# Row maxima of an attention search from 2048-column batches in four row tiles, with two score banks

### Which function is being tuned?

```python
def _causal_attention(Q, K, V):
    scores = jnp.einsum('bhqd,bhkd->bhqk', Q, K) / jnp.sqrt(D)
    scores = jnp.where(causal, scores, -jnp.inf)
    probs = jax.nn.softmax(scores, axis=-1)
    return jnp.einsum('bhqk,bhkd->bhqd', probs, V)
# x: (1, 4096, 512) f32, 16 heads of 32; xn = _layernorm(x)
# Qf, Kf: projections of xn, 24 standard and 8 low features a head, weighted by w_std, w_rec
return x + einsum('btc,oc->bto', attention(Qf, Kf, V), W_proj) + ffn(xn)
# ffn: 512 -> 1536 gate and up, silu, 1536 -> 512, weights cast to float8_e4m3fn
```

### Which lines change?

Row maxima of full chunks (512 keys that lie wholly before the queries) are taken from the leading halves alone. Four copies of them are loaded to the four groups of 32 partitions, and one batch is four matmuls of 32 rows by 128 columns, 512 keys wide, each in a row tile and a PSUM bank of its own; one maximum reads 2048 columns of four banks and writes four row blocks. A head has 28 such batches, two for the remaining pairs of blocks below the diagonal, and four for the diagonal, which keep all halves. One set of four search banks is used in the loop (a second one, the banks of scores and outputs, for the first head). The scores have two banks in place of three. Batches stand at the end of a slot, behind its product, and begin in slots 3 to 66 of the 72: most two slots apart, eight times one, twice three. The copies of the following head are loaded once the last batch that reads them is done.

```diff
--- before.py
+++ after.py
@@ -627,38 +627,38 @@
-CHUNK_BLOCKS = QT // P
-
-
-def max_chunks():
-    chunks = []
-    for r in range(NB):
-        paired = r // 2 * 2
-        for j in range(0, paired, CHUNK_BLOCKS):
-            chunks.append(([r], j, min(CHUNK_BLOCKS, paired - j), True))
-        if r % (2 * TB) == 2 * TB - 2:
-            chunks.append((list(range(r - 2 * TB + 2, r + 1, 2)), None, 1, False))
-        if r % TB == TB - 1:
-            chunks.append(([r - 2, r], None, 2, False))
-    return chunks
+GROUPS = NB // TB
+HALF_GROUPS = GROUPS // 2
+
+
+def search_batches():
+    early, late = range(HALF_GROUPS), range(HALF_GROUPS, GROUPS)
+    rows = lambda groups: [("rows", g, j) for g in groups for j in range(g)]
+    return rows(early) + [("rest", 0, None)] + rows(late) + [("rest", 1, None)] \
+        + [("diag", g, None) for g in range(NB // (2 * TB))]
 PAIRS = score_pairs()
-CHUNKS = max_chunks()
+BATCHES = search_batches()
 NPAIR = len(PAIRS)
 NIT = 2 * NPAIR
 in_halves = lambda n: n % 3 != 0
 splits_before = lambda n: sum(1 for m in range(n) if in_halves(m))
 NSPLIT = splits_before(NIT)
-NCHUNK = len(CHUNKS)
+NBATCH = len(BATCHES)
 EARLY_Q = T - QT
 EARLY_K = T // 2
-LATE_CHUNK = min(c for c in range(NCHUNK) if CHUNKS[c][0][-1] * P >= EARLY_K)
-BANKS = 3
-MAXIMA = NB // CHUNK_BLOCKS + 1
+LATE_BATCH = BATCHES.index(("rows", HALF_GROUPS, 0))
+DIAG_BATCH = BATCHES.index(("diag", 0, None))
+BANKS = 2
+TILES = P // D
+REST = GROUPS - 1
+DIAG = GROUPS
+MAXIMA = GROUPS + 1
+COPIES = 2 * 16
 FIRST_SLOT = 3
-LAST_SLOT = NPAIR - 6
+LAST_SLOT = NPAIR - 5
 PV_LAG = 3
 OUT_LAG = 1
 NP_BUF = 6
@@ -675,25 +675,23 @@
     return sum(st[3] for st in PAIRS[n % NPAIR][1])
-def chunk_slots():
-
-    blocks_of = lambda chunk: len(chunk[0]) * chunk[2]
+def batch_slots():
+
     span = [width_of(n) if FIRST_SLOT <= n < LAST_SLOT else 0 for n in range(NPAIR)]
-    total, done, slot, slots = sum(blocks_of(c) for c in CHUNKS), 0, FIRST_SLOT, []
-    for chunk in CHUNKS:
-        while (done + blocks_of(chunk) / 2) * sum(span) >= total * sum(span[:slot + 1]) and slot < LAST_SLOT - 1:
+    slot, slots = FIRST_SLOT, []
+    for c in range(NBATCH):
+        while (c + 0.5) * sum(span) >= NBATCH * sum(span[:slot + 1]) and slot < LAST_SLOT - 1:
             slot += 1
         slots.append(slot)
-        done += blocks_of(chunk)
     return slots
-CHUNK_SLOT = chunk_slots()
-
-
-def chunks_at(slot):
-
-    return [c for c in range(NCHUNK) if CHUNK_SLOT[c] == slot]
+BATCH_SLOT = batch_slots()
+
+
+def batches_at(slot):
+
+    return [c for c in range(NBATCH) if BATCH_SLOT[c] == slot]
 EARLY = H - 2
@@ -759,9 +757,12 @@
         parts = sb("parts", [P, RING, 4, QT], F32)
         early_sums = parts[0:EARLY * SPREAD, 0, 0:2, :]
         attn_part = sb("attn_part", [P, 2, 2, CC, QT], F16)
-        scores = [ctx.enter_context(nc.psum_tensor(f"scores{n}", [P, QT], F32)) for n in range(BANKS)]
-        search = [ctx.enter_context(nc.psum_tensor(f"search{n}", [P, QT], F32)) for n in range(BANKS)]
-        out_ps = [ctx.enter_context(nc.psum_tensor(f"out_ps{n}", [P, QT], F32)) for n in (0, 1)]
+        q_rep, k_rep = (attn_part[:, m, :, :, :].rearrange("p k c q -> p (k c q)") for m in (0, 1))
+        search_ps = ctx.enter_context(nc.psum_tensor("search", [P, TILES, QT], F32))
+        other_ps = ctx.enter_context(nc.psum_tensor("scores_out", [P, 2 * BANKS, QT], F32))
+        search = [search_ps[:, n, :] for n in range(TILES)]
+        scores = [other_ps[:, n, :] for n in range(BANKS)]
+        out_ps = [other_ps[:, BANKS + n, :] for n in (0, 1)]
         probs_high = probs[:, :, :].rearrange("p b q -> p (b q)").bitcast(BF16)\
             .rearrange("p (b q two) -> p b q two", b=NP_BUF, two=2)
@@ -769,6 +770,8 @@
         early_loaded = [sem("early_loaded0"), sem("early_loaded1")]
         late_loaded = [sem("late_loaded0"), sem("late_loaded1")]
         v_loaded = [sem("v_loaded0"), sem("v_loaded1")]
+        rep_early = sem("rep_early")
+        rep_late = sem("rep_late")
         shift_loaded = [sem("shift_loaded0"), sem("shift_loaded1")]
         scores_ready = sem("scores_ready")
         exp_done = sem("exp_done")
@@ -806,57 +809,75 @@
         block = ctx.enter_context(nc.Block())
-        def bank_of(base, c):
-
-            banks = search + scores if base is first else search
-            return banks[c % len(banks)]
+        def search_set(base, c):
+
+            return other_ps if base is first and c % 2 else search_ps
         def pe_search(pe, base, b, c):
-            rows, j, blocks, paired = CHUNKS[c]
-            bank = bank_of(base, c)
+            kind, g, j = BATCHES[c]
+            banks = search_set(base, c)
             if c == 0:
-                pe.wait_ge(early_loaded[b], base["loads"][b])
+                pe.wait_ge(rep_early, base["copies"])
                 if base is not first:
                     pe.wait_ge(shift_ready, base["head"])
-            if c == LATE_CHUNK:
+            if c == LATE_BATCH:
+                pe.wait_ge(rep_late, base["copies"])
+            if c == DIAG_BATCH:
+                pe.wait_ge(early_loaded[b], base["loads"][b])
                 pe.wait_ge(late_loaded[b], base["loads"][b])
-            before = c - (2 * BANKS if base is first else BANKS)
-            if before >= 0:
-                pe.wait_ge(search_used, base["chunk"] + (before + 1))
-            if paired:
-                r = rows[0]
-                for h in HALVES:
-                    mm = nc.tensor.matmul(bank[h:h + 2 * D, 0:blocks * P],
-                                          q_sb[b][0:ROWS, r * P + h:r * P + h + 2 * D],
-                                          k_sb[b][0:ROWS, j * P:(j + blocks) * P], start=True, stop=True)
+            used = c - 1 if base is first else c
+            if used > 0:
+                pe.wait_ge(search_used, base["chunk"] + used)
+            if kind == "rows":
+                for x in range(TILES):
+                    tile, r = slice(x * D, (x + 1) * D), g * TB + x
+                    mm = nc.tensor.matmul(banks[:, x, :], q_rep[tile, r * P:(r + 1) * P],
+                                          k_rep[tile, j * QT:(j + 1) * QT], start=True, stop=True)
+            elif kind == "rest":
+                for y in (0, 1):
+                    for x in range(TILES):
+                        tile, r = slice(x * D, (x + 1) * D), (g * HALF_GROUPS + x) * TB
+                        mm = nc.tensor.matmul(banks[:, x, y * 2 * P:(y + 1) * 2 * P],
+                                              q_rep[tile, (r + 2 + y) * P:(r + 3 + y) * P],
+                                              k_rep[tile, r * P:(r + 2) * P], start=True, stop=True)
             else:
-                width = blocks * P
-                for x, r in enumerate(rows):
-                    for h in HALVES:
-                        nc.tensor.matmul(bank[h:h + 2 * D, x * width:(x + 1) * width],
-                                         q_sb[b][0:ROWS, r * P + h:r * P + h + 2 * D],
-                                         k_sb[b][0:ROWS, (r + 1) * P - width:(r + 1) * P],
-                                         start=True, stop=False)
-                    for h in HALVES:
-                        mm = nc.tensor.matmul(bank[h:h + 2 * D, (x + 1) * width - P:(x + 1) * width],
-                                              keep["ident16"][:, h:h + 2 * D], keep["mask_qk"][:, :],
-                                              start=False, stop=True)
+                first_row = g * 2 * TB
+                for bank, rows, blocks in ((0, (0, 2, 4, 6), 1), (1, (1, 3), 2), (2, (5, 7), 2)):
+                    width = blocks * P
+                    for x, at in enumerate(rows):
+                        r = first_row + at
+                        for h in HALVES:
+                            nc.tensor.matmul(banks[h:h + 2 * D, bank, x * width:(x + 1) * width],
+                                             q_sb[b][0:ROWS, r * P + h:r * P + h + 2 * D],
+                                             k_sb[b][0:ROWS, (r + 1) * P - width:(r + 1) * P],
+                                             start=True, stop=False)
+                        for h in HALVES:
+                            mm = nc.tensor.matmul(banks[h:h + 2 * D, bank, (x + 1) * width - P:(x + 1) * width],
+                                                  keep["ident16"][:, h:h + 2 * D], keep["mask_qk"][:, :],
+                                                  start=False, stop=True)
             mm.then_inc(search_ready, 1)
         def dve_search(dve, base, c):
-            rows, j, blocks, paired = CHUNKS[c]
-            bank = bank_of(base, c)
+            kind, g, j = BATCHES[c]
+            banks = search_set(base, c)
             dve.wait_ge(search_ready, base["chunk"] + (c + 1))
-            if paired:
-                ins = nc.vector.reduce_max(row_max[:, rows[0], j // CHUNK_BLOCKS:j // CHUNK_BLOCKS + 1],
```

(48 more changed lines are left out.)

### What did one profiled run look like?

One profiled execution on the slowest core, in us unless ns is written; L12 is line 12 of the kernel. 1 busy time (PEld: TensorE's weight loads), 2 busy tenths in 40 slices (PEclk: granted clock), 3 DMA queues, 4 the chain that ended last, 5 costly groups with the idle time before them and its releaser, 6 DMA issues.

```text
span 2955.5 us, 65153 instructions
## 1 busy us (share of the span) xinstructions
PE 2748.9 (93%) x21913; PEld 1753.7 (59%) x21936; DVE 1802.2 (61%) x2920; ACT 1497.5 (51%) x2830; POOL 1393.7 (47%) x846
## 2 busy tenths in 40 slices
PE   4899999999979999999999999999999999996785
PEld 1344444444424876777777778678677677773232
DVE  6633333333368876876877778678678677782543
ACT  4422222222302666666676666666666666764332
POOL 1000000000012776776777677677677677775443
PEclk9999999999966999999999999999999999998888
DMA  7211001100140112021121121120111211203443
GB/s 270 75 58 57 21 36 57 57 28 28 57 86 9 28 50 53 25 53 50 26 57 30 44 59 31 45 53 27 51 47 28 57 31 43 64 19 104 146 126 115
DMA packets 144873, 170.09 MB, mean 58 GB/s; under 512 B 75980, under 2 KB 93900, under 8 KB 144540
## 3 DMA queue, kind: packets, MB, share of 16 engines
q1 hardware_dynamic: 139628, 152.99, 17.8%
q10 hardware_dynamic: 4912, 12.87, 1.4%
HBM read 89.94 MB, written 75.76 MB: 56 GB/s over the span
## 4 chain that ended last, share of the span: by engine, by line
PE 58%; issue 5%; DVE 3%; POOL 3%; DMA 1%; ACT 1%; SPq 0%; POOLq 0%; ACTq 0%
PE out_ps L1016 15%; PE scores L975 14%; PE search L829 14%; PE out_ps L1004 10%; DVE row_max L851 3%; POOL probs_low L930 2%; PE search L836 2%; PE search L1062 1%; PE search L841 1%; POOL parts L951 1%; PE scores L980 1%; PE out_ps L998 1%; DMA parts<-inverse_scratch 0%; ACT probs L1166 0%; DVE v_parts L1111 0%
## 5 line engine op out<-in xcount | busy, mean ns | idle before, releaser
L930 POOL TENSOR_TENSOR probs_low<-probs 128x1024 f16<-128x1024 f32 (+2 forms) x768 | 1296.4, 1703 | 605.0 <-ACT probs L1166 540.2
L1166 ACT ACTIVATE probs<-scores 128x512 f32<-128x512 f32 (+3 forms) x2304 | 1173.7, 561 | 717.7 <-PE scores L975 476.2
L851 DVE TENSOR_REDUCE row_max<-search 128x1 f32<-128x512 f32 (+1 forms) x1983 | 1193.9, 651 | 370.2 <-PE search L829 362.3
L975 PE MATMUL scores<-q_sb,k_sb 97*64 97x512 f16 (+3 forms) x4608 | 1056.6, 366 | 61.1 <-ACT probs L1166 39.3
L829 PE MATMUL search<-k_sb,q_sb 96*64 96x512 f16 (+1 forms) x3966 | 905.6, 376 | 18.2 <-POOL v_parts L915 12.9
L975 PEld LDWEIGHTS scores<-q_sb,k_sb 97*64 97x64 f16 x4608 | 431.4, 110 | 250.6 <-ACT probs L1166 81.0
L1016 PE MATMUL out_ps<-probs,v_parts 128*64 128x512 bf16 (+3 forms) x3072 | 560.3, 365 | 0.0
L829 PEld LDWEIGHTS search<-k_sb,q_sb 96*64 96x64 f16 x3966 | 386.5, 111 | 142.8 <-DVE row_max L851 35.5
L1004 PE MATMUL out_ps<-probs,v_sb 128*64 128x512 f32 (+1 forms) x1536 | 462.2, 593 | 0.0
L1016 PE MATMUL out_ps<-probs_low,v_parts 128*64 128x512 f16 (+3 forms) x1536 | 394.6, 354 | 0.0
L909 POOL MEMSET k_sb<- 1x4096 f16 x2 | 7.0, 3507 | 739.4 <-POOLq L51 739.3
(11 more groups left out here) (134 smaller groups left out, 1843.9 us busy)
## 6 DMA issues: line engine op xcount, KB each, us to landing
out_scratch<-out_sb SPq DMA_DIRECT2D x120, 256.0 KB
qk_scratch<-qk_part SPq DMA_DIRECT2D x128, 128.0 KB, 2.0
v_scratch<-v_rows SPq DMA_DIRECT2D x32, 512.0 KB, 2.6
v_sb<-v_scratch SPq DMA_DIRECT2D x16, 1024.0 KB, 11.1
parts<-out_scratch SPq DMA_DIRECT2D x32, 512.0 KB
k_sb<-qk_scratch SPq DMA_DIRECT2D x96, 128.0 KB, 2.6
q_sb<-qk_scratch SPq DMA_DIRECT2D x48, 224.0 KB, 3.9
x_sb<-in_x SPq DMA_DIRECT2D x8, 1024.0 KB, 14.3
```

Source lines behind the costliest of these rows:

```text
L851: ins = nc.vector.reduce_max(row_max[:, rows[0], j // CHUNK_BLOCKS:j // CHUNK_BLOCKS + 1], bank[:, 0:blocks * P], AX.X)
L930: nc.gpsimd.tensor_tensor(probs_low[:, buf, 0:width], probs[:, n % NP_BUF, 0:width], probs_high[:, n % NP_BUF, 0:width, 1], ALU.subtract)\
L975: mm = nc.tensor.matmul(bank[h:h + 2 * D, 0:width], k_sb[s][0:ROWS + 1, j * P + h:j * P + h + 2 * D], q_sb[s][0:ROWS + 1, i * QT + q0:(i + ...
L1166: nc.scalar.activation(probs[:, n % NP_BUF, col:col + width], scores[m % BANKS][:, 0:width], ACT.Exp, scale=EXP_SCALE).then_inc(exp_done, 1)
```

### How fast was the old version?

| what | value |
|---|---|
| time, median of 3 runs | 2956.17 us (2950.15 to 2957.05) |
| profiled execution, its own time | 2957.36 us |
| its span | 2955.5 us |
| busy over the span | PE 93%, VectorE 61%, ScalarE 51%, GpSimd 47% |
| from 1170 to 2700 us (1530 us of the head loop) | PE 1490.19, VectorE 1115.24, ScalarE 1018.20, GpSimd 1084.22 us busy; granted clock 0.99 |
| from 200 to 980 us | PE 744.67 us busy; granted clock 0.93 |
| from 2750 to 2955 us | PE 143.07 us busy; granted clock 0.85 |

### What was expected?

It took the handovers of one search-bank set and two score banks to bound the head loop: fifteen heads at +3.5 us (+52 us) and about 10 us for the last, 2956 + 62 = 3018 us; predicted 3015 us, 8 in 10 between 2885 and 3110.

### Faster or slower?

New time over old: 1.106, so slower.

The changed kernel takes 3267.18 us, median of 4 runs (3259.74 to 3269.64), against 2953.57 us for the kernel before (median of 4): a ratio of 1.106, 95% interval 1.103 to 1.108, 314 us more. The forecast was 3015 us, 2885 to 3110.

What follows compares the result with a forecast made beforehand.

Steps and rivals of the forecast that it cites:

- two serial handovers: In the head loop, between TensorE and its banks' readers: one set of search banks and two score banks would eat the saving.
- 119 us a head: Head loop: 110 us for the 34 batches plus 10 to 12 us for slots without, less some overlap.
- 1.45 us for every slot: Two score banks: score latency, both exponentials and the return were estimated to give 1.45 us a slot.
- 3.25 us for two slots and a batch: Head loop: two slots and a batch together take about 3.25 us; a single-slot gap takes 3.1 us.
- cycle in 3.1 us: Single search set: maximum 2.28 us, 0.65 us from matmul start to reader, some 0.15 us back, so 3.1 us a batch.
- strongest way to the other side: Handovers 0.3 us shorter, batch cycle 2.8 us, a head 111 us, kernel near 2900 us; faster overall was given 0.33.
- the second score step: With two score banks, a slot's second score step must wait for the exponential of the slot before.
- About 19 us a head: TensorE's search: about 128 chunk pairs become 28 batches and two small ones, 19 us less if four tiles stream together.
- About equal: The first head's search is VectorE's before and after, so its time stays about equal.
- The 10 us forecast for the last head: The last head, without a search, was to lose about 10 us to the two score banks.
- Idle time: TensorE's clock, shown at 0.6 where it idles much: more idle time in the loop could only add time.

### Why was the prediction right in direction and wrong in size?

**Main cause.** The kernel became slower by 314 us, and about 230 of them are one thing: the new loads of copies. They bring 2 MB a head in a form whose outermost dimension is four, ran on a quarter of the 16 DMA engines (share 0.25, four packets under way at once) and took some 28 us, from their issue to the landing of the row behind them. The 8 KB shift row was issued 10.8 us after them in the same queue and landed in 16.4 us (median) in place of 1.9. TensorE, which cannot start the next head without it, waited 195.4 us in 15 heads. It then worked its first products on the 1.2 GHz clock (0.67 and 0.86 us became 1.28 and 1.68), which is the likely home of the rest, some 2 us a head. With the same bytes in the same queue written as loads of 32 partitions the kernel took 3036.8 us. The Trainium skill ("DMA: Bandwidth & Descriptors", Why a DMA increments its semaphore by 16 and not by 1) says that the number of engines is the largest, up to 16, that divides the slowest dimension of both sides: four against 128 partitions gives four, 32 gives 16. The shares 0.25 and 1.02 agree.

**The step that failed: the terms of the sum.** The prediction priced two serial handovers between TensorE and the engines that empty its banks, and had no term for the new DMA traffic. It was to be priced from the queue: what is issued ahead of the shift row, how far ahead, and on how many engines. The missing term measured 15.1 us a head: with all heads searched on the data of the first and no copies loaded in the loop, the kernel took 3041.4 us against 3267.2.

**What it did price nearly held, in part by luck.** It forecast 119 us a head and 3018 us by its sum; without copies a head took 121.4 us and the kernel 3041 us. As a loss against before that is 6.0 us a head where 3.5 were forecast. The direction was right for these reasons too, but they are only 82 to 87 of the 314 us (with the copies loaded by 32 partitions, and without copies). The luck lies in the parts of the sum. It took 1.45 us for every slot, a figure that its own parts don't give (0.65 of latency and two exponentials of 0.596 are 1.84 us already), and 3.25 us for two slots and a batch. In the kernel without copies a full-width slot with no search in it took 1.18 us (median), about the time of its two exponentials back to back, and one with search 2.01 us: 3.19 us together. One part was too long and the other too short.

**One set of search banks.** A batch was said to cycle in 3.1 us. The maximum was sized well, 2.28 against 2.29 us, but the handover measured 0.45 and 0.06 us in place of 0.65 and 0.15: the cycle is 2.80 us, the value of the prediction's own strongest way to the other side. That way gave 111 us a head and did not come, because the 34 slots of a head that hold search took 2.06 us on average. Halving the maxima gave back 6.0 us a head, nearly all of it in those slots (70.2 to 64.6 us a head; the 38 others took 51.5 us in both).

**Two score banks.** The prediction had the second score step wait for the exponential of the slot before. That wait was the right mechanism, and its size depends on what stands beside it. In the kernel before, two banks in place of three cost 1.8 us a head; beside the fast search, without copies and with half maxima, a third bank saved 9.1 us a head (115.4 to 106.3), three quarters of it in the slots that hold search (64.6 to 57.7 us a head).

**Where TensorE's saving went.** About 19 us a head were to be saved if four row tiles stream together. They do (four matmuls in 0.39 us). Copies, long maxima and the missing score bank cost 14.7, 6.0 and 9.1 us a head, as kernels without copies, then with half maxima, then with a third score bank took them away one after another; only then does a head take 106.3 us, 9.1 less than before. That last kernel searches three row blocks of four and takes the maxima of two, so it bounds what this form can give and is no version of it. A further part of the 19 us is lost around the batches, which the prediction left out. In that kernel the first matmul of a batch starts 0.31 us (median) after the last product matmul, where a score matmul starts 0.21 us after one, and the next score matmul 0.32 us after the batch starts, where one of 512 columns makes way in 0.21. Some 0.2 us for each of 28 batches are an estimated 6 us a head.

**First and last head.** "About equal" held for the first (929.3 and 930.0 us). The 10 us forecast for the last head did not come: 295.2 and 295.4 us behind the last head_max. The last head is without a search, but other work stands beside it: its exponentials stretch from 2666.4 to 2901.2 us before and from 2976.2 to 3213.8 us after, 3.3 us a slot in both. The output projection runs there and is TensorE's largest item before (78.7 us from 2666 to 2901 us), with the sums of the heads on GpSimd and VectorE. That two banks are no limit at this pace is argued from these rows; no run tried it.

**The clock.** Idle time was said to be able only to add. It did, by the slow products behind the wait. What it was read from was something else: the two slices at 0.6 have TensorE busy for 7 tenths and for 9 tenths or more, in the first search, and not idle.

### What carries over to other kernels?

When a change adds a load, place it in its queue and ask which small, urgent transfer is issued behind it; then count how many DMA engines its outermost dimension lets it use, since here a share that stood at 0.25 meant that the form and not the bytes set the time. Moving such a load only changes who waits for it (output stores and the next search, when it was put behind the shift row); mending its form removed the whole cost. And a buffer that costs 1.8 us a head beside slow work can cost 9.1 beside fast work: price it in the kernel that the change makes, not in the one it leaves.

### What did the runs show of the hardware?

- Loads from DRAM to SBUF of 4 x 32 x 2048 f16 whose outermost dimension is four held a DMA share of 0.25 to 0.26 at 84 to 101 GB/s, with four packets of 4 KB under way, each 0.16 us; the same bytes by 32 partitions each reached 1.02 to 1.05 at 228 to 242 GB/s, with 13 to 20 under way, each 0.29 us.
- An 8 KB row issued beside those slow copies landed in 16.4 us behind them in their queue, in 4.9 us from another queue, and in 1.9 us with nothing in the way.
- Four matmuls of 32 rows by 128 columns, 512 wide, in four row tiles and four banks, span 0.39 us; the score matmuls behind a batch start 0.32 to 0.33 us after the batch does (1503.28 to 1503.61, 1506.08 to 1506.40 us), and 0.32 us after a batch of three too.
- A maximum over 2048 columns of four banks took 2.29 us, on the line through the 256 and 512 wide ones of before, 0.419 and 0.685 us (2.28).
